# Graph attention with label bias: masks of first tiles bank by bank, and the last tile in halves

## What was changed

The mask of each superblock's first tile becomes two instructions, one per bank, the first released by a new semaphore after the first bank's last matmul; the second tile's first chunk of logits runs bank by bank behind them. In the last superblock the second tile's logits run bank by bank and ahead of the transposes and values of the superblock before. Its mask, softmax, exponentials and transposes run in halves of 8 heads, its values in two parts, and the additions of the superblock before stand behind its softmax.

```diff
--- before.py
+++ after.py
@@ -185,6 +185,10 @@
         tr_done, wT_ready, pv_done, fin_ready = sem("tr_done"), sem("wT_ready"), sem("pv_done"), sem("fin_ready")
 
         junk_set = sem("junk_set")
+        half_done, half_masked = sem("half_done"), sem("half_masked")
+        end_done, end_masked, end_max, end_shifted, end_exp = (
+            sem("end_done"), sem("end_masked"), sem("end_max"), sem("end_shifted"), sem("end_exp"))
+        end_den, end_rden, half_ready = sem("end_den"), sem("end_rden"), sem("half_ready")
         NFOLD = KC * KC
         WARM = 3
         CHUNKS = (0, 2, 1, 3)
@@ -300,8 +304,18 @@
 
                 g, k, b = t // 2, t % 2, t // 2 // SPB
                 ns = slice(k * P, (k + 1) * P)
-                if first == 0:
+                if first == 0 and k == 0:
                     free(pe, masked, t)
+                if first == 0 and k == 1:
+                    for h in range(2):
+                        if h == 0:
+                            pe.wait_ge(half_masked, g + 1)
+                        else:
+                            pe.wait_ge(masked, t)
+                        for a, m in ((sh, t_hi), (sh, t_lo), (sl, t_hi)):
+                            mm(lgP[:, h, 0:HALF], a[:, 0, ns], m[:, b, 0, h * HALF:(h + 1) * HALF],
+                               a is sh and m is t_hi, False)
+                    first = 1
                 for c in range(first, end):
                     if k == 0 and c % 2 == 0:
                         pe.wait_ge(sl_ready, 2 * g + c // 2 + 1)
@@ -319,7 +333,23 @@
                     pe.wait_ge(gc_ready, 2 * (b + 1))
                 for h in range(2):
                     last = mm(lgP[:, h, 0:HALF], vbT[0:VK, k, :], rep[0:VK, b, h * HALF:(h + 1) * HALF], False, True)
+                    if k == 0 and h == 0:
+                        last.then_inc(half_done, 1)
                 last.then_inc(lg_done, 1)
+
+            def last_logits(h):
+
+                t = NT - 1
+                b = B - 1
+                ns = slice(P, 2 * P)
+                if h == 0:
+                    pe.wait_ge(masked, t)
+                for c in range(KC):
+                    for a, m in ((sh, t_hi), (sh, t_lo), (sl, t_hi)):
+                        mm(lgP[:, h, 0:HALF], a[:, c, ns], m[:, b, c, h * HALF:(h + 1) * HALF],
+                           c == 0 and a is sh and m is t_hi, False)
+                mm(lgP[:, h, 0:HALF], vbT[0:VK, 1, :], rep[0:VK, b, h * HALF:(h + 1) * HALF], False, True)\
+                    .then_inc(end_done, 1)
 
             def turn_edges(g):
 
@@ -333,8 +363,8 @@
 
                 if e == 0 and t % 2 == 0:
                     pe.wait_ge(w_ready, t // 2 + 1)
-                if e == 0 and t == NT - 1:
-                    pe.wait_ge(w_ready, NSG + 1)
+                if t == NT - 1:
+                    pe.wait_ge(half_ready, e + 1)
                 free(pe, wT_ready, 2 * (t - 1) + e + 1)
                 for j in range(4):
                     last = nc.tensor.transpose(trP[0:WR, e, j * P:(j + 1) * P],
@@ -342,18 +372,19 @@
                                                ident[:, :])
                 last.then_inc(tr_done, 1)
 
-            def values(g):
+            def values(g, first=0, end=NBLK):
 
                 b = g // SPB
-                pe.wait_ge(wT_ready, 4 * (g + 1))
+                pe.wait_ge(wT_ready, 4 * (g + 1) - (1 if end < NBLK else 0))
                 if g == 0:
                     pe.wait_ge(vt_in, 16 * VT_DMAS)
-                for e in range(NBLK):
+                for e in range(first, end):
                     for r in range(2):
                         rs = slice(r * WB, r * WB + WK)
                         last = mm(sP[g % 2][e % 4 * DH:(e % 4 + 1) * DH, r, e // 4 * SN:(e // 4 + 1) * SN],
                                   vt[rs, b, e * DH:(e + 1) * DH], wT[rs, e, :], False, True)
-                last.then_inc(pv_done, 1)
+                if end == NBLK:
+                    last.then_inc(pv_done, 1)
 
             def consts(b, e):
 
@@ -477,6 +508,8 @@
                 if g >= 1:
                     turned(2 * g - 2, 0)
                     turned(2 * g - 2, 1)
+                if g == NSG - 1:
+                    continue
                 logits(2 * g + 1, 0, 1)
                 if g >= 1:
                     turned(2 * g - 1, 0)
@@ -499,10 +532,17 @@
                     value_rows(1)
                 elif g + 1 < NSG:
                     turn_edges(g + 1)
-            for t in (NT - 2, NT - 1):
-                turned(t, 0)
-                turned(t, 1)
-            values(NSG - 1)
+            last_logits(0)
+            last_logits(1)
+            turned(NT - 3, 0)
+            turned(NT - 3, 1)
+            values(NSG - 2)
+            turned(NT - 2, 0)
+            turned(NT - 2, 1)
+            turned(NT - 1, 0)
+            turned(NT - 1, 1)
+            values(NSG - 1, 0, NBLK // 2)
+            values(NSG - 1, NBLK // 2, NBLK)
 
         @block.scalar
         def _(act):
@@ -541,9 +581,14 @@
                 act.wait_ge(shifted, g + 1)
                 nc.scalar.activation(both, both, ACT.Exp).then_inc(exp_ready, 1)
 
-            def last_exponentials(k):
-                act.wait_ge(shifted, NSG + k)
-                nc.scalar.activation(logit[k], logit[k], ACT.Exp).then_inc(exp_ready, 1)
+            def last_exponentials():
+                act.wait_ge(shifted, NSG)
+                nc.scalar.activation(logit[0], logit[0], ACT.Exp).then_inc(exp_ready, 1)
+
+            def half_exponentials(h):
+                act.wait_ge(end_shifted, h + 1)
+                half = logit[1][:, h * HALF:(h + 1) * HALF]
+                nc.scalar.activation(half, half, ACT.Exp).then_inc(end_exp, 1)
 
             def edges_out(g):
                 act.wait_ge(vbT_done, g + 1)
@@ -613,7 +658,7 @@
                 if g >= 1:
                     weights_out(2 * g - 2)
                     if g == NSG - 1:
-                        last_exponentials(0)
+                        last_exponentials()
                     weights_out(2 * g - 1)
                 if g + 1 < NSG:
                     self_hi(g + 1, 0)
@@ -622,7 +667,8 @@
                         consts_hi(1, 1)
                     exponentials(g)
                 else:
-                    last_exponentials(1)
+                    half_exponentials(0)
+                    half_exponentials(1)
                 if g == 0:
                     values_out(1)
                 elif g + 1 < NSG:
@@ -693,9 +739,21 @@
             def mask(t):
 
                 n = t // TPG
-                dve.wait_ge(lg_done, t + 1)
                 dve.wait_ge(cap_ready, n + 1)
                 free(dve, w_ready, t // 2)
+                if t % 2 == 0:
+                    for h in range(2):
+                        if h == 0:
+                            dve.wait_ge(half_done, t // 2 + 1)
+                        else:
+                            dve.wait_ge(lg_done, t + 1)
+                        nc.vector.tensor_tensor(
+                            logit[0][:, h * HALF:(h + 1) * HALF].rearrange("p (a n) -> p a n", n=DM),
+                            lgP[:, h, 0:HALF].rearrange("p (a n) -> p a n", n=DM),
+                            cap[:, n % 2, t % TPG, :].unsqueeze(1).to_broadcast([P, H // 2, DM]),
+                            ALU.min).then_inc(half_masked if h == 0 else masked, 1)
+                    return
+                dve.wait_ge(lg_done, t + 1)
                 nc.vector.tensor_tensor(
                     logit[t % 2].rearrange("p (a h n) -> p a h n", a=2, n=DM),
                     lgP[:, :, 0:HALF].rearrange("p a (h n) -> p a h n", n=DM),
@@ -704,6 +762,57 @@
 
             soft = both.rearrange("p (g m) -> p g m", m=NG)
             NS = H * ND
+            NH = NS // 2
+
+            def last_flags(k):
+
+                dve.wait_ge(tr_done, 4 * (NSG - 1) - 2 + 2 * k)
+                nc.vector.tensor_scalar(w_both[:, k, :, DM:DM + 1].rearrange("p e n -> p (e n)"),
+                                        rowsum[:, (NSG - 1) % 2, k:k + 1].to_broadcast([P, H]),
+                                        0.0, None, ALU.not_equal).then_inc(wz_ready, 1)
+
+            def half_gs(h):
+                return slice(NS + h * NH, NS + (h + 1) * NH)
+
+            def half_mask(h):
+
+                t, n = NT - 1, NGR - 1
+                dve.wait_ge(end_done, h + 1)
+                dve.wait_ge(cap_ready, n + 1)
+                nc.vector.tensor_tensor(
+                    logit[1][:, h * HALF:(h + 1) * HALF].rearrange("p (a n) -> p a n", n=DM),
+                    lgP[:, h, 0:HALF].rearrange("p (a n) -> p a n", n=DM),
+                    cap[:, n % 2, t % TPG, :].unsqueeze(1).to_broadcast([P, H // 2, DM]),
+                    ALU.min).then_inc(end_masked, 1)
+
+            def half_max(h):
+
+                dve.wait_ge(end_masked, h + 1)
```

(70 more changed lines are left out.)

## The computation

```python
B, N, L, F, H, NONGT = 2, 2048, 11, 512, 16, 20
def gat(self_feat, cond_adj, label_bias, Wq, bq, Wk, bk, Wout, bout):
    kv = self_feat[:, :20]
    qh = (self_feat @ Wq.T + bq).reshape(B, N, H, 32)
    kh = (kv @ Wk.T + bk).reshape(B, 20, H, 32)
    aff = einsum('bnhd,bmhd->bnhm', qh, kh) / sqrt(32)
    aff = where(cond_adj[:, :, None, :] > 0, aff, -9e15) + label_bias[:, :, None, :]
    w = softmax(aff, axis=-1)
    out_t = einsum('bnhm,bmf->bnhf', w, kv)
    return einsum('bnhf,hgf->bnhg', out_t, Wout).reshape(B, N, F) + bout
def forward(v, q, adj, ...):
    q_exp = where((v.sum(-1) == 0)[..., None], 0, q[:, None, :])
    self_feat = concat([v, q_exp], -1) @ W_self.T + b_self
    output = self_feat
    for d in range(2):
        A = (adj if d == 0 else swapaxes(adj, 1, 2))[:, :, :20, :]
        output = output + gat(self_feat, A.sum(-1), A @ w_bias + b_bias, Wq[d], ...)
    return v + relu(output)
```

## The kernel as it stood

| | us |
|---|---|
| time, median of 3 runs | 327.67 (327.31 to 329.25) |
| the profiled execution's own time | 326.81 |
| its span in the trace | 325.0 |
| TensorE busy / its weight loads busy | 312.6 / 282.4 |
| VectorE busy | 250.1 |
| ScalarE busy | 139.3 |
| GpSimd busy | 77.7 |

### Profiler output for the unedited kernel

One profiled execution on the slowest core, in us unless ns is written; L12 is line 12 of the kernel. 1 busy time (PEld: TensorE's weight loads), 2 busy tenths in 40 slices (PEclk: granted clock), 3 DMA queues, 4 the chain that ended last, 5 costly groups with the idle time before them and its releaser, 6 DMA issues.

```text
span 325.0 us, 6450 instructions
## 1 busy us (share of the span) xinstructions
PE 312.6 (96%) x2618; PEld 282.4 (87%) x2618; DVE 250.1 (77%) x408; ACT 139.3 (43%) x251; POOL 77.7 (24%) x74
## 2 busy tenths in 40 slices
PE   8999999999999999999999999999999999999944
PEld 4878979689999999999999999898989898989932
DVE  6975995978688787888688868786979597938781
ACT  4751832453526252616261626262625344443321
POOL 3038000312053203420253024402431151202000
PEclk9999999999999999999999999999999999999995
DMA  7998062027050525043413523160408050301011
GB/s 238 398 399 318 3 223 96 3 72 279 27 196 2 221 87 185 12 148 160 130 67 103 204 80 118 61 246 31 165 2 305 0 197 3 129 2 67 0 65 67
DMA packets 15552, 41.47 MB, mean 128 GB/s; under 512 B 1921, under 2 KB 2209, under 8 KB 15522
## 3 DMA queue, kind: packets, MB, share of 16 engines
q1 hardware_dynamic: 15522, 41.05, 35.1%
HBM read 32.48 MB, written 8.39 MB: 126 GB/s over the span
## 4 chain that ended last, share of the span: by engine, by line
PE 90%; DVE 5%; DMA 2%; issue 1%; ACT 1%; SPq 1%; DVEq 0%
PE lgP L273 42%; PE sP L273 33%; PE trP L340 9%; PE trP L273 4%; DMA xT<-in_xT 2%; PE trP L329 1%; DVE den L729 1%; DVE mx L712 1%; DVE area_c L748 1%; DVE keyblk L835 1%; SPq L204 1%; DVE area_a L699 0%; DVE sl L690 0%; ACT xh L513 0%; DVE area_a L714 0%
## 5 line engine op out<-in xcount | busy, mean ns | idle before, releaser
L273 PE MATMUL lgP<-t_hi,sh 128*128 128x320 f32 x256 | 65.6, 338 | 0.8 <-DVE sl L690 0.2
L273 PE MATMUL sP<-xh,w_hi 128*128 128x256 f32 x256 | 62.7, 283 | 0.3 <-ACT xh L513 0.3
L273 PE MATMUL sP<-xh,w_lo 128*128 128x256 f32 x256 | 62.6, 283 | 0.0
L273 PE MATMUL lgP<-t_hi,sl 128*128 128x320 f32 x256 | 58.3, 309 | 0.0
L273 PE MATMUL lgP<-t_lo,sh 128*128 128x320 f32 x256 | 58.1, 308 | 0.0
L528 ACT ACTIVATE sh<-sP 128x512 fp32r<-128x512 f32 x32 | 18.9, 597 | 87.7 <-PE sP L273 85.7
L536 ACT ACTIVATE area_c<-trP 106x512 f32<-106x512 f32 x64 | 36.4, 595 | 46.0 <-PE trP L340 46.0
L273 PEld LDWEIGHTS lgP<-t_hi,sh 128*128 128x128 f32 x256 | 40.1, 189 | 11.7 <-issue 7.0
L273 PEld LDWEIGHTS sP<-xh,w_hi 128*128 128x128 f32 x256 | 48.8, 191 | 0.9 <-ACT xh L513 0.8
L273 PEld LDWEIGHTS sP<-xh,w_lo 128*128 128x128 f32 x256 | 48.8, 191 | 0.1
L273 PEld LDWEIGHTS lgP<-t_lo,sh 128*128 128x128 f32 x256 | 42.7, 188 | 0.0
(11 more groups left out here) (129 smaller groups left out, 442.6 us busy)
## 6 DMA issues: line engine op xcount, KB each, us to landing
out<-area_c SPq DMA_DIRECT2D x32, 256.0 KB, 2.3
adj_sb<-in_adj SPq DMA_DIRECT2D x8, 880.0 KB, 6.2
xT<-in_xT SPq DMA_DIRECT2D x11, 512.0 KB, 4.0
xn<-in_xn SPq DMA_DIRECT2D x8, 512.0 KB, 6.9
area_b<-in_xn SPq DMA_DIRECT2D x8, 512.0 KB, 4.7
area_b<-in_xT SPq DMA_DIRECT2D x5, 512.0 KB, 4.6
area_c<-in_wkT SPq DMA_DIRECT2D x8, 256.0 KB, 6.8
area_b<-in_wq SPq DMA_DIRECT2D x8, 256.0 KB, 8.7
```

What stands on the lines that cost most here:

```text
L273: return nc.tensor.matmul(o, a, b, start=start, stop=stop, skip_group_check=True)
```

## On the chip

Faster: a run takes 2.4% less time than it did.

| | before | after |
|---|---|---|
| time, median (us) | 327.49 (327.02 to 329.25) | 320.18 (319.47 to 320.59) |
| ratio to before | | 0.9762, interval 0.9727 to 0.9798 |
| the profiled execution's own time | 326.81 | 320.59 |
| its span | 325.0 | 318.8 |
| first mask begins | 51.56 | 52.39 |

The kernel became 7.3 us faster by the medians, 6.2 us by the two profiled executions. The last three rows of the table split the 6.2 us: 0.83 us lost ahead of the first mask, 3.44 us gained from there to the last superblock (252.13 against 248.69 us), 4.67 us gained from there to the last additions (17.46 against 12.79 us), and 1.08 us lost behind them (3.85 against 4.93 us).

What follows compares the result with a forecast made beforehand. The prediction took TensorE to bound the loop, busy for 96% of the span. It summed 3.7 us (loop) + 4.5 us (end) = 8.2 us off 327.67, so 319.5 us, 8 times in 10 between 317.5 and 323.0.

Steps and rivals of the forecast that it cites:

- The wait in the loop: Second tile's logits: weight loads wait 0.29 us for the first tile's mask; nearly all of 3.7 us should come back.
- the 13 waits behind 90 us: Loop: the weight loads' wait for the first tile's mask, counted 13 times, 3.7 us in all.
- The end up to the last additions: Kernel's end: earlier last weights, fewer transposes and half of the values behind them, together 4.5 us.
- the last weights 1.7 us earlier: Last tile's softmax: last half's weights near 314.7 instead of 316.4, despite some fixed cost of short instructions.
- 1.4 us each for the last transposes and the last values: Kernel's end: four transposes instead of eight and half of the values, TensorE hardly idle, about 1.4 us less for each.
- set 1.5 us at risk: Kernel's end: if TensorE still slows there, 1.5 us of the gain are lost.
- The way to slower: Added short instructions make VectorE pace each superblock by 0.4 us, tail's gain eaten: about 331 us; slower by over 1%: 0.02.

Runs made afterwards that it cites:

- the loop's part alone: Kernel before with the halved first-tile masks, their semaphores and the first chunk of logits by banks, old end kept: 323.68 us (before 327.41).
- the end's part alone: Kernel after with the first tiles' masks whole, second tiles' logits as before, and the old order of waits: 323.91 us (before 327.81).

## Review

### Why the prediction was right

The main cause of the measured 7.3 us is two things that add up: TensorE no longer stands still for the mask of the first tile in each superblock but the last, and the last tile's weights reach a TensorE that is still at full clock, earlier and in halves. With the loop's part alone the kernel took 323.68 us (before 327.41), with the end's part alone 323.91 (before 327.81), with both 320.18.

- **The wait in the loop (foreseen 3.7 us, measured 3.44 us in the trace, 3.7 us alone).** Before, the weight loads of the second tile's logits waited 0.28 to 0.29 us in every superblock from the second on for the mask of 0.82 us. With one bank released after the first half they begin right behind the transposes, and a superblock takes 16.61 us instead of 16.89. That the early release does it was shown by taking only it away: with the mask still in halves, but TensorE waiting for both, the waits of 0.30 us came back and the kernel took 324.59 us (with the early release 320.18). The mechanism was right; that the size came so near is in part luck. The forecast counted the 13 waits behind 90 us, but two more lay ahead of that. Of the 15 the change removed 14: the last superblock still waits 0.30 us, since its logits wait for the whole mask. From the third superblock's mask to the last one's the trace gained 3.64 us, 0.28 us in each of 13 superblocks. Ahead of that nothing came back: in the second superblock TensorE's wait for ScalarE's copies grew from 0.28 to 0.60 us and used up what the mask's wait had given, and from the first superblock's mask to the second's it took 0.13 us longer, for a reason that stays open.
- **How that wait was found.** In the chain of waits it shows as 0.04 us of "issue", since the modelled ends of the matmuls fill the gap; the weight loads show 0.29 us. The Trainium skill, page "Perfetto Trace Analysis", section "Identifying the Most-Contended Engine", says that the busy share of pipelined matmuls is no good measure of how near a kernel is to TensorE's limit, and has the busy share of the weight loads used instead, beside the share of peak arithmetic. This case agrees: the matmuls were busy for 96% of the span before and the weight loads for 87%, and the 0.28 to 0.29 us per superblock that the loads showed are what came back.
- **The end up to the last additions (foreseen 4.5 us, measured 4.67 us).** The forecast had the last weights 1.7 us earlier; they came 2.07 us earlier (12.76 to 10.69 us after the last superblock's first transposes). It had 1.4 us each for the last transposes and the last values; they gave 1.30 (1.95 to 0.65 us) and 1.29 us (2.04 to 0.75 us).
- **What of the end is order, halves and clock.** With the new order and the values in two parts, but the last tile otherwise undivided, the additions began 14.85 us after the last superblock's first transposes; before it was 17.46 us, after 12.79. So order and divided values give 2.61 us: the weights come 1.76 us earlier, and the stretch from there to the additions shrinks from 4.70 to 3.85 us although TensorE's clock falls as before. The halves of the tile give 2.06 us more: the weights come another 0.31 us earlier, and the stretch shrinks to 2.10 us, with half the transposes in it and the clock up. What the clock alone can do was measured in the old end: keeping TensorE busy there with five matmuls of unused data, and changing nothing else, took 1.61 us off the 4.70 us. How the 1.75 us that the halves take off the stretch divide between the clock and the smaller pieces no run separates. All these are readings of single traces; by the medians the undivided tile cost 1.0 us, within overlapping intervals.
- **The clock.** TensorE had idled 4.62 us ahead of the last transposes in the old end and ran them at a granted clock of 0.50; with the undivided tile in the new order it idled 2.02 us and got 0.52; with the halves it idles 0.56 us and keeps 1.00. The forecast held it for likely that the clock stays up and set 1.5 us at risk; the runs show that the new order alone would not have kept it up, and that the halves do. The Trainium skill, page "TensorE: Matmul & The Clock Gate", section "What's actually happening", has two levels, 1.2 and 2.4 GHz, with the lower one as the default that activity lifts; the windows here show these two, 0.50 and 1.00, and 0.52 or 0.75 where a window holds some of each.
- **What the forecast didn't hold.** It let the stores follow the additions as before. In the profiled execution the last two stores took 2.05 us to issue instead of 0.93, and the span ended 4.93 us after the additions began instead of 3.85. In the two kernels that had the same end and the old masks, and in the one that waited for both halves, these two stores took 0.93 us. So the loss doesn't follow from the new end; single issues of over 1 us for loads stand also elsewhere in the traces, at 244 and 261 us before. What draws them out stays open, and so does how often they fall on the last stores: one execution of each kernel was traced. Nor is the 0.93 us by which the first load of the inputs landed later in that execution a part of the change: that load took between 5.30 and 6.77 us in the chains of waits of seven of the kernels here, which all issue it alike.
- **The way to slower.** The forecast saw a way to 331 us: the added short instructions delay VectorE until it paces each superblock by 0.4 us and eats the gain of the end. That sum doesn't come out as it stands (0.4 us in 16 superblocks are 6.4 us, or 334 us with nothing gained), and it didn't happen in the loop: two short masks cost 0.89 us of VectorE instead of 0.82, and no transposes wait there for VectorE's weights. At the end VectorE does set the pace, in both kernels: the chain of waits lies on it from 304.38 to 311.72 us after, and, but for one exponential on ScalarE, from 307.70 to 316.40 us before. The short instructions didn't eat the gain there; the weights came 2.07 us earlier all the same.

### What to carry to other kernels

Look for waits of a busy TensorE in its weight loads, not in its matmuls; where a consumer empties two banks in one instruction, release the first bank by an instruction of its own and order the next matmuls by bank, so that the second half is hidden behind work on the first. At the end of a kernel put work that is independent of the last softmax ahead of what depends on it, and let the last tile through in halves: the smaller pieces shorten TensorE's idle time ahead of the last work, here from 2.02 to 0.56 us, and keep its clock up, which alone was worth 1.6 us of 4.7 in the old end. When undoing a part of a change for a test, undo the order of the waits too.

### What had not been expected

The order in which waits are written ahead of one instruction has a price. With the wait that ends last written last of three, every whole mask of a first tile released TensorE 0.10 us later: the weight loads waited 0.39 us instead of 0.29 us, 5.0 us instead of 3.7 over 13 superblocks, and the kernel took 325.29 us instead of 323.91 (against before 0.9930, 0.9910 to 0.9951, and 0.9889, 0.9857 to 0.9921; these intervals overlap, and the traces are clearer than the times). The chain of waits shows an entry of VectorE's sequencer of 0.05 us for that wait, which isn't there with the other order. The kernel after has this order too; in the loop the transposes hide it there, and in the last superblock, whose logits wait for the whole mask, the chain shows the entry again.
